# Scaling the selection matrix between two scans of the next step instead of at the end of the step

## The chip, the cores and the metric

One core of a Trainium2 chip runs the whole program. The metric is the device time of one launch in microseconds (us).

## What is computed

A block over x of 4 x 256 tokens of 256 features: a gated recurrence over the tokens, a differential attention with 16 heads on its output, a mixing and normalisation, and a feed-forward network in which each token goes to one of 8 experts with ternary weights. What matters here is the recurrence and the attention:

```python
gi = x @ W_ih + b_ih                    # per token, known in advance
gh = h @ W_hh + b_hh                    # per step, from the state
r = sigmoid(i_r + h_r); z = sigmoid(i_z + h_z)
n = tanh(i_n + r * h_n)
h = (1 - z) * n + z * h                 # 256 steps, one after the other
...
scores = q @ k * hd ** -0.5, causal; p = softmax(scores)
attn = p1 @ v - lam * (p2 @ v)
```

## The kernel before

The 256 steps of the recurrence are a chain, 8 of them to an iteration of a hardware loop. All other work until the end of the attention is laid between them. After each iteration its 8 tokens of 4 sequences are projected to queries, keys and values, and the attention of the iteration before is done in 8 units, one per step, each a sequence and half of the heads. A unit passes through the steps as a pipeline: scores (TensorE, line 1304), maxima (`maxima`, VectorE, one step lag 4), exponentials (ScalarE, line 607), the inverse of their sum (`inverse`, lag 5), Cm = selection matrix x inverse (`join`, line 927, lag 5), the weights turned with Cm (TensorE `turn`, line 1317, lag 6), a copy (ScalarE, line 614), the mixing product (TensorE `mix`, lines 1328 and 1329, lag 7), and the masked products and sums (`own_products`, `own_sums`, lag 8). With constants U = 8 and P = 128 keys in the first half, T = 256 in the second (L and Lp are the widths of this and the last iteration).

A step of the recurrence: TensorE has put the input gates into bank_R, bank_Z and bank_N (lines 1211, 1219, 1225, 1226: the input matmuls) and adds the products with the state hp (line 1248 reset and update, line 1276 candidate). VectorE scans the sums (line 860: rsum, zsum, nsum; in the second half the reset gate is scanned too, `packed`). ScalarE makes tanh of rsum (d0n, line 593), of zsum (tz, line 598) and of nsum (d1h, line 600). VectorE turns these into the new state: d0h (line 876), two scans hp and h (line 860), the low part hp (line 888, on which h_rdy tells TensorE and GpSimd that the state is there), and a copy (line 889). GpSimd makes the masked queries qb (line 500), the rotary products and sums of keys and queries (lines 473 to 486) and refills gates (line 458). In 24 iterations, 9 of them in the second half, the weights of an expert matrix are made ternary on the side (ScalarE lines 621, 624, 652).

Each engine works in the order in which its code is written, an iteration's function unrolled over its steps; engines meet at semaphores. On VectorE the order of a step in the second half is

```python
gates(v, s, packed)      # rsum (waits r_mm), zsum (waits z_mm), nsum (waits n_mm, r_act)
own_products; update; own_sums; state
(expert_scale, add_parts, add_values in some steps)
for lag, stage in ((L_E, inverse), (L_S, maxima), (L_E, join)): stage(...)
```

TensorE's order in a step is: state products for r, z and n; expert or projection work in some steps; score; turn (waits c_rdy); mix; input matmuls of the next step.

Of the kernel before, what the change touches and what calls it, by code (L numbers as in the profile page):

```python
# [13 lines left out]
P = 128  # L14
B, T, D = 4, 256, 256
# [57 lines left out]
def adaln_attn_ffn(nc, x, cond, W_ih, W_hh, b_ih, b_hh, Wq, Wk, Wv, Wo, lq1, lk1, lq2, lk2, ln_w, ln_b,  # L73
                   rms_w, Wk2, Wo2, gamma, beta, router, wg, wu, wd, consts, out):
    with ExitStack() as ctx:
# [266 lines left out]
        L_Q, L_S, L_E, L_T, L_O, L_P = 2, 4, 5, 6, 7, 8  # L342
        assert U == UNITS == 8

        def unit(n, lag, L, Lp):

            if n >= lag:
                return (n - lag, L) if L else None
            return (n - lag + UNITS, Lp) if Lp else None
# [5 lines left out]
        def counter(i):  # L355

            known = {}

            def value(k):
                if k not in known:  # L360
                    known[k] = i * U + k
                return known[k]
            return value
# [5 lines left out]
        def side_by_side(s, L, Lp):  # L369

            return L == T and not (Lp == P and s == 0)

        def past(eng, what, value):

            if not (isinstance(value, int) and value <= 0):
                eng.wait_ge(what, value)
# [371 lines left out]
        def _(dve):  # L748
            v = nc.vector
# [68 lines left out]
            def remainder(c):  # L818
                if c >= 4:
                    dve.wait_ge(g_p3, c - 3)  # L820
                dve.wait_ge(gi_rd, c + 1)
                STT(tb4(grem[:, c % 4]), tb4((bS, bA, bO, bP)[c % 4][:]), biasc[:, c % 6:c % 6 + 1], g_at(c)[:, :, :, 0],
                    ALU.add, ALU.subtract).then_inc(g_r1, 1)

            def third(c):
                dve.wait_ge(g_p2, c + 1)
                TT(g_at(c)[:, :, :, 2], tb4(grem[:, c % 4]), g_at(c)[:, :, :, 1], ALU.subtract).then_inc(g_p3, 1)
# [7 lines left out]
            def late_constants():  # L835

                dve.wait_ge(ld["late"], N_LATE)
                for k in range(2):
                    v.tensor_tensor_reduce(out=lamj[:, k], in0=lam8[:, 2 * k], in1=lam8[:, 2 * k + 1], scale=1.0,
                                           scalar=0.0, op0=ALU.mult, op1=ALU.add,  # L840
                                           accum_out=lams[:, k:k + 1]).then_inc(lam_d, 1)
                TS(lnwb[:], lnwb[:], 1.0 - LAMBDA_INIT, None, ALU.mult).then_inc(lam_rdy, 1)
                TT(wqr[:, 0], wqr[:, 0], wqr[:, 1], ALU.mult).then_inc(lam_rdy, 1)

            def lambda_selection():

                for c, dst in enumerate((wk2T, wo2T)):
                    dve.wait_ge(tr2_mm, c + 1)
                    v.tensor_copy(dst[:].rearrange("p k n -> p (k n)"), (bS, bA)[c][:]).then_inc(tr2_cp, 1)
                dve.wait_ge(tr2_mm, 3)  # L850
                v.tensor_copy(rT[:].rearrange("p k e -> p (k e)"), bO[:, 0:KC * E]).then_inc(tr2_cp, 1)
                dve.wait_ge(lam_e, 1)
                link(TT(lams[:, 4:5], lams[:, 3:4], lams[:, 2:3], ALU.subtract))
                link(TS(lams[:, 4:5], lams[:, 4:5], -LAMBDA_INIT, None, ALU.add))
                link(STT(lams[:, 5:6], C["odd"], lams[:, 4:5], C["even"], ALU.mult, ALU.add))
                link(TS(selL[:], C["sel"], lams[:, 5:6], None, ALU.mult))
# [5 lines left out]
            def gates(v, u, packed):  # L862

                if packed:
                    dve.wait_ge(r_mm, v(u + 1))
                    scan(rsum[:], d0z[:], bR[:, 0:24]).then_inc(r_sum, 1)
                dve.wait_ge(z_mm, v(u + 1))
                scan(zsum[:], d0z[:], bZ[:, 0:24]).then_inc(z_sum, 1)
                dve.wait_ge(n_mm, v(u + 1))
                dve.wait_ge(r_act, v(u + 1))  # L870
                scan(nsum[:], d0n[:], bN[:, 0:48]).then_inc(n_sum, 1)

            def update(v, u):

                dve.wait_ge(z_act, v(u + 1))
                TS(d0h[:, :, 2], tz[:], 0.5, -0.5, ALU.mult, ALU.add).then_inc(w_new, 1)  # L876

            def state(v, u):

                dve.wait_ge(n_act, v(u + 1))  # L880
                dve.wait_ge(w_new, v(u + 1))
                if u == 0:
                    dve.wait_ge(hist_rdy, v(1))
                scan(hp[:, u], d0h[:], flat(d1h[:])).then_inc(hi_new, 1)
                scan(h32[:, u % 2], d0h[:], flat(d1h[:])).then_inc(h_new, 1)
                dve.wait_ge(h_new, v(u + 1))
                dve.wait_ge(hi_new, v(u + 2))
                TT(hp[:, u, :, 1], h32[:, u % 2, :, 2], hp[:, u, :, 2], ALU.subtract).then_inc(h_rdy, 1)  # L888
                nc.vector.tensor_copy(d1h[:, :, 1:3],
                                      h32[:, u % 2, :, 2].unsqueeze(2).broadcast_to([P, 8, 2])).then_inc(hcp, 1)  # L890
# [5 lines left out]
            def add_parts(v):  # L896

                dve.wait_ge(proj_mm, v(0))
                past(dve, kv_rdy, v(-8))
                nc.vector.tensor_reduce(qkv[:, 0:4], parts[:, 0:4], AX_X, ALU.add).then_inc(qk_rd, U)  # L900

            def add_values(v):

                dve.wait_ge(qk_rd, v(0))
                past(dve, v_rdy, v(-8))
                nc.vector.tensor_reduce(qkv[:, 4:6], parts[:, 4:6], AX_X, ALU.add).then_inc(proj_rd, U)
                nc.vector.stream_shuffle(rot[:].rearrange("p m c -> p (m c)"),
                                         qkv[:, 0:4, :].rearrange("p m c -> p (m c)"), swap).then_inc(rot_rdy, U)
# [13 lines left out]
            def join(v, s, n, L):  # L922

                p = n % 2
                dve.wait_ge(rld, v(s - L_E - 7))
                past(dve, at_mm, v(s - L_E - 9))
                TT(Cm[:, p], selL[:], rl[:, p:p + 1].broadcast_to([P, 64]), ALU.mult).then_inc(c_rdy, 1)  # L927

            def own_products(v, s, n, L):

                dve.wait_ge(o_mm, v(s - L_P - 7))
                TT(om[:, n % 2], bO[:, 0:64].rearrange("p (h q) -> p h q", h=8),  # L932
                   C["hmask"].unsqueeze(2).broadcast_to([P, 8, U]), ALU.mult).then_inc(o_rd, 1)

            def own_sums(v, s, n, L):
                b, h = at_unit(n)
                dve.wait_ge(o_rd, v(s - L_P - 7))
                if n == 0:
                    past(dve, aa_rdy, v(-16))
                nc.vector.tensor_reduce(AT[:, h].rearrange("p (q b) -> p q b", b=B)[:, :, b],  # L940
                                        om[:, n % 2].rearrange("p h q -> p q h"), AX_X, ALU.add).then_inc(att_done, 1)
# [16 lines left out]

            def iteration(i, recurrence, L, Lp, w):
                v = counter(i)  # L960
                for s in range(U):
                    own = unit(s, L_P, L, Lp)
                    if recurrence:
                        gates(v, s, side_by_side(s, L, Lp))
                    if own:
                        own_products(v, s, *own)
                    if recurrence:
                        update(v, s)
                    if own:
                        own_sums(v, s, *own)  # L970
                    if recurrence:
                        state(v, s)
                        v(s + 3)
                    if isinstance(i, int) and i == 0:
                        if s < 6:
                            remainder(6 + s)
                        if 1 <= s < 7:
                            third(5 + s)
                        if s == 6:
                            late_constants()  # L980
                        if s == 7:
                            lambda_selection()
                    if w is not None and 2 <= s <= 6:
                        expert_scale(i, v, s, w)
                    if s == 1 and L:
                        add_parts(v)
                    if s == 2 and L:
                        add_values(v)
                    for lag, stage in ((L_E, inverse), (L_S, maxima), (L_E, join)):
                        un = unit(s, lag, L, Lp)  # L990
                        if un:
                            stage(v, s, *un)

            schedule(dve, iteration)


# [567 lines left out]
```

## Time and profile before

| | |
|---|---|
| median of 3 runs | 850.9 us (850.67 to 854.31) |
| the profiled execution | 853.61 us, span 851.6 us |
| TensorE matmul busy | 747.9 us, 88% of the span |
| TensorE weight loads busy | 648.3 us, 76% |
| VectorE busy | 685.5 us, 80% |
| ScalarE, GpSimd busy | 463.7 us, 278.2 us |
| mean granted TensorE clock | 0.936 of full speed |
| chain that ended last | PE 38%, DVE 37%, issue 11%, ACT 10% |

PE is TensorE's matmuls, PEld its weight loads, DVE VectorE, ACT ScalarE, POOL GpSimd, SP SyncE. Busy shares are means over the whole span; in the recurrence every engine waits for others in each step, so the order of single instructions says more than the shares. Neighbouring instructions of one engine can overlap in a profile, since one starts while the other still empties.

### The profile page before, as it was taken

To read this page: it belongs to the slowest core of one execution; us is meant where nothing else is said; L and a number is where in the kernel's file an instruction comes from. 1 tells how busy PE (TensorE), PEld (TensorE's weight loads), DVE (VectorE), ACT (ScalarE), POOL (GpSimd) and SP (SyncE) were. 2 spreads that over 40 slices of the span, in tenths; PEclk is the share of its full clock that TensorE was granted. 3 is DMA by queue.
4 is the path that set the end of the run, shared out by engine and by line. 5 is a ranking of instruction groups with operands and counts; after the bars stand their busy time and mean duration, and the time that the engine had idled before them with its cause. 6 is when DMAs were issued, how large, how long until landed. Compare 5 with 4: busy or idle time off the path is not lost.

```text
span 851.6 us, 38036 instructions
## 1 busy us (share of the span) xinstructions
PE 747.9 (88%) x12926; PEld 648.3 (76%) x12926; DVE 685.5 (80%) x3700; ACT 463.7 (54%) x1792; POOL 278.2 (33%) x692
## 2 busy tenths in 40 slices
PE   4366999999999999999999999999999999637986
PEld 2134899988999999888888888888899988425344
DVE  3845788888888888888888888888888886847795
ACT  2445366666666666666666666666555555315411
POOL 2330333343343334433333333333333332013430
PEclk9777599999999999999999999999999999765899
DMA  7100000000000000000000000000000000000000
GB/s 251 28 1 2 3 15 12 12 12 12 25 12 12 12 12 12 12 23 5 16 12 12 12 12 12 12 12 0 3 0 0 0 0 2 0 0 1 1 20 31
DMA packets 13185, 13.54 MB, mean 16 GB/s; under 512 B 2300, under 2 KB 12376, under 8 KB 13144
## 3 DMA queue, kind: packets, MB, share of 16 engines
q1 hardware_dynamic: 13144, 13.01, 4.9%
q8 instruction: 23, 0.38, 0.2%
q14 instruction: 18, 0.15, 0.1%
HBM read 11.96 MB, written 1.05 MB: 15 GB/s over the span
## 4 chain that ended last, share of the span: by engine, by line
PE 38%; DVE 37%; issue 11%; ACT 10%; DVEq 1%; DMA 1%; SPq 1%; POOL 0%; ACTq 0%; POOLq 0%
PE bank_R L1266 4%; DVE nsum L860 4%; PE bank_A L1317 4%; DVE hp L860 3%; PE bank_M L1304 3%; PE bank_P L1290 3%; ACT d0n L593 3%; PE bank_Z L1248 3%; DVE Cm L927 3%; DVE d0h L876 3%; PE bank_N L1276 2%; DVE h L860 2%; PE bank_S L1304 2%; DVE hp L888 2%; DVE nmx L914 2%
## 5 line engine op out<-in xcount | busy, mean ns | idle before, releaser
L500 POOL TENSOR_TENSOR qb<-qT,cf 128x128 f32<-128x128 f32 x256 | 119.9, 474 | 136.3 <-DVE hp L888 78.6
L1317 PE MATMUL bank_A<-Cm,pr 128*128 128x64 f32 x768 | 128.6, 276 | 0.3 <-ACT As L614 0.3
L1317 PEld LDWEIGHTS bank_A<-Cm,pr 128*128 128x128 f32 x768 | 106.3, 192 | 17.8 <-DVE Cm L927 1.7
L614 ACT COPY As<-bank_A 128x192 f32<-128x192 f32 (+1 forms) x256 | 87.6, 342 | 31.8 <-PE bank_A L1320 30.5
L860 DVE TENSOR_TENSOR_SCAN nsum<-d0n,bank_N 128x48 f32<-128x48 f32 x256 | 64.4, 252 | 35.8 <-ACT d0n L593 30.2
L1248 PE MATMUL bank_Z<-hp,whp 128*128 128x32 f16 x2048 | 93.0, 184 | 0.0
L1329 PE MATMUL bank_O<-As 128*128 128x64 f32 x512 | 92.3, 262 | 0.4 <-DVE om L932 0.2
L1266 PE MATMUL bank_R<-hp,whp 128*128 128x32 f16 x2192 | 84.6, 182 | 8.3 <-DVE hp L888 5.8
L1276 PE MATMUL bank_N<-hp,whp 128*128 128x16 f16 x2048 | 89.4, 173 | 0.0
L1329 PEld LDWEIGHTS bank_O<-As 128*128 128x128 f32 x512 | 78.4, 193 | 0.7 <-issue 0.7
L1266 PEld LDWEIGHTS bank_R<-hp,whp 128*128 128x128 f16 x2192 | 68.6, 96 | 12.8 <-DVE hp L888 9.2
L600 ACT ACTIVATE d1h<-nsum 128x8 f32<-128x8 f32 x256 | 55.7, 217 | 40.2 <-DVE nsum L860 38.2
L598 ACT ACTIVATE tz<-zsum 128x8 f32<-128x8 f32 x256 | 52.6, 206 | 45.3 <-DVE zsum L860 45.3
L1304 PE MATMUL bank_S<-ar_k,qb 128*128 128x128 f32 (+1 forms) x256 | 74.0, 371 | 3.3 <-POOL qb L500 3.2
L593 ACT ACTIVATE d0n<-rsum 128x8 f32<-128x8 f32 x119 | 25.8, 216 | 86.8 <-DVE rsum L860 86.8
L1304 PE MATMUL bank_M<-ar_k,qb 128*128 128x128 f32 (+1 forms) x256 | 72.9, 367 | 0.0
L927 DVE TENSOR_TENSOR Cm<-selL,rl 128x64 f32<-128x64 f32 x256 | 71.8, 280 | 0.0
L1320 PE MATMUL bank_A<-cf,ar_v 128*128 128x128 f32 x256 | 71.7, 280 | 0.0
L888 DVE TENSOR_TENSOR hp<-h,hp 128x8 f16<-128x8 f32 x256 | 47.1, 184 | 29.6 <-DVE h L860 0.2
L1248 PEld LDWEIGHTS bank_Z<-hp,whp 128*128 128x128 f16 x2048 | 70.5, 96 | 0.0
L1276 PEld LDWEIGHTS bank_N<-hp,whp 128*128 128x128 f16 x2048 | 69.7, 96 | 0.0
L940 DVE TENSOR_REDUCE AT<-om 128x8 f32<-128x64 f32 x256 | 68.6, 268 | 1.2
(348 smaller groups left out, 2161.1 us busy)
## 6 DMA issues: line engine op xcount, KB each, us to landing
ar_att<-in_L_ffn_wg SPq DMA_DIRECT2D x8, 256.0 KB, 2.6
ar_att<-in_L_ffn_wu SPq DMA_DIRECT2D x8, 256.0 KB, 2.6
ar_att<-in_L_ffn_wd SPq DMA_DIRECT2D x8, 256.0 KB, 2.6
xtb<-in_x SPq DMA_DIRECT2D x4, 256.0 KB, 5.3
out<-ar_v SPq DMA_DIRECT2D x32, 32.0 KB, 1.8
ar_whh<-in_L_cond_W_hh SPq DMA_DIRECT2D x1, 768.0 KB, 4.5
ar_wih<-in_L_cond_W_ih SPq DMA_DIRECT2D x1, 768.0 KB, 7.4
cf<-in_consts SPq DMA_DIRECT2D x1, 571.0 KB, 5.2
```

What stands on the lines that cost most here:

```text
L500: g.tensor_tensor(qb[:, n % 4], qT[:, h, :, b].unsqueeze(1).broadcast_to([P, SM, U]), C["qmask"].unsqueeze(2).broadcast_to([P, SM, U]), AL ...
L614: a.copy(As[:, p, 0:w], bA[:, 0:w]).then_inc(at_cp, 1)
L860: scan = lambda o, d0, d1: nc.vector.tensor_tensor_scan(flat(o), flat(d0), d1, 0.0, ALU.mult, ALU.add)
L927: TT(Cm[:, p], selL[:], rl[:, p:p + 1].broadcast_to([P, 64]), ALU.mult).then_inc(c_rdy, 1)
L940: nc.vector.tensor_reduce(AT[:, h].rearrange("p (q b) -> p q b", b=B)[:, :, b], om[:, n % 2].rearrange("p h q -> p q h"), AX_X, ALU.add).t ...
L1248: last = mm(to[:, :, :, 0:2], w(g, m, k, wp), h[:, k, :, 1:3].unsqueeze(1).broadcast_to([P, wide // 8, B, 2]), start=False, stop=(k == KC ...
L1266: last = mm(copies(bR, wide // B)[:, :, o:o + B], w(0, m, k, wp), h[:, k, :, part].unsqueeze(1).broadcast_to([P, wide // B, B]), start=Fal ...
L1276: last = mm(bN[:, o:o + 24].rearrange("p (b d c) -> p b d c", d=2, c=3)[:, :, :, 0:2], w(2, m, k, wp), h[:, k, :, 1:3].unsqueeze(2).broadc ...
L1304: mm(bank[:, 0:L], qb[:, n % 4].rearrange("p h q -> p (h q)"), kT[:, h, b, 0:L], start=True, stop=False, skip_group_check=True)
L1317: mm(bA[:, c * 64:(c + 1) * 64], pr[:, n % 2, c * P:(c + 1) * P], Cm[:, n % 2], start=True, stop=True)
L1320: nc.tensor.transpose(bA[:, o:o + P], vT[:, h, b, L - P:L], ident).then_inc(at_mm, 1)
L1329: mm(bO[:, 0:64], As[:, n % 2, w:w + P], As[:, n % 2, w - 64:w], start=(L == P), stop=True).then_inc(o_mm, 1)
```

## The change

In the iterations whose attention is 256 keys wide, and in those that finish them, VectorE no longer issues the join at the end of a step. It issues the same instruction for the same unit in the next step, behind zsum and before nsum. In the first of these iterations the first step has none, since the iteration before has done it in the old place. The first half is as it was.

```diff
                 dve.wait_ge(z_mm, v(u + 1))
                 scan(zsum[:], d0z[:], bZ[:, 0:24]).then_inc(z_sum, 1)
+
+            def candidate(v, u):
+
                 dve.wait_ge(n_mm, v(u + 1))
                 dve.wait_ge(r_act, v(u + 1))
                 scan(nsum[:], d0n[:], bN[:, 0:48]).then_inc(n_sum, 1)
...
                 v = counter(i)
+                late = L == T or (L == 0 and Lp == T)
                 for s in range(U):
                     own = unit(s, L_P, L, Lp)
                     if recurrence:
                         gates(v, s, side_by_side(s, L, Lp))
+                    un = unit(s, L_T, L, Lp)
+                    if un and late and not (s == 0 and Lp == P):
+                        join(v, s - 1, *un)
+                    if recurrence:
+                        candidate(v, s)
                     if own:
                         own_products(v, s, *own)
...
                         un = unit(s, lag, L, Lp)
-                        if un:
+                        if un and not (stage is join and late):
                             stage(v, s, *un)
```

VectorE's order in the middle of an iteration of the second half, before (one step's end and the next one's start):

```order
L920 RECIPROCAL rl<-lsum 128x1 [waits ex]
L914 TENSOR_REDUCE nmx<-bank_M 128x1 [waits ex,s_mm]
L927 TENSOR_TENSOR Cm<-selL,rl 128x64 [waits at_mm,rld]
L860 SCALAR_TENSOR_TENSOR rsum<-d0z,bank_R 128x24 [waits r_mm]
L860 SCALAR_TENSOR_TENSOR zsum<-d0z,bank_Z 128x24 [waits z_mm]
L860 SCALAR_TENSOR_TENSOR nsum<-d0n,bank_N 128x48 [waits r_act,n_mm]
L932 TENSOR_TENSOR om<-bank_O,cf 128x64 [waits o_mm]
```

And in the change (lines behind the new function have moved by 3):

```order
L923 RECIPROCAL rl<-lsum 128x1 [waits ex]
L917 TENSOR_REDUCE nmx<-bank_M 128x1 [waits ex,s_mm]
L860 SCALAR_TENSOR_TENSOR rsum<-d0z,bank_R 128x24 [waits r_mm]
L860 SCALAR_TENSOR_TENSOR zsum<-d0z,bank_Z 128x24 [waits z_mm]
L930 TENSOR_TENSOR Cm<-selL,rl 128x64 [waits at_mm,rld]
L860 SCALAR_TENSOR_TENSOR nsum<-d0n,bank_N 128x48 [waits r_act,n_mm]
L935 TENSOR_TENSOR om<-bank_O,cf 128x64 [waits o_mm]
```

Cm has gone from in front of rsum to in front of nsum. The second place is the first step of an iteration, in the change:

```order
L923 RECIPROCAL rl<-lsum 128x1 [waits ex]
L915 REGISTER_ALU
L917 TENSOR_REDUCE nmx<-bank_S 128x1 [waits ex,s_mm]
L860 SCALAR_TENSOR_TENSOR rsum<-d0z,bank_R 128x24 [waits r_mm]
L860 SCALAR_TENSOR_TENSOR zsum<-d0z,bank_Z 128x24 [waits z_mm]
L376 REGISTER_ALU [waits rld]
L930 TENSOR_TENSOR Cm<-selL,rl 128x64 [waits at_mm]
L860 SCALAR_TENSOR_TENSOR nsum<-d0n,bank_N 128x48 [waits r_act,n_mm]
```

There a register operation for the wait has moved along with Cm.

## Rows read from the trace of the kernel before

**Rows 1.** Busy time by window: PE, PEld, DVE, ACT, POOL (count), PEclk, DMA, GB/s

```profile
444.90:551.10 106.20, 104.39 (x1812) 93.83 (x1811) 89.14 (x561) 64.67 (x271) 36.04 (x100) 1.00 0.04 12
643.34:663.44 20.10, 19.81 (x362) 18.12 (x358) 17.15 (x109) 10.91 (x49) 7.07 (x20) 1.00 0.00 0
```

**Rows 2.** Group of Cm on VectorE, 444.9 to 551.1 us: busy us, mean ns, idle before

```profile
L927 DVE TENSOR_TENSOR Cm<-selL,rl 128x64 f32<-128x64 f32 x40 | 11.8, 295 | 0.0
```

**Rows 3.** Timeline of VectorE, step a: start us, duration us, instruction, [idle before <- releaser]

```profile
485.76 0.42 DVE L914 TENSOR_REDUCE nmx<-bank_M 128x1 f32<-128x256 f32 x1
486.10 0.22 DVE L927 TENSOR_TENSOR Cm<-selL,rl 128x64 f32<-128x64 f32 x1
486.23 0.20 DVE L860 TENSOR_TENSOR_SCAN rsum<-d0z,bank_R 128x24 f32<-128x24 f32 x1
486.35 0.18 DVE L860 TENSOR_TENSOR_SCAN zsum<-d0z,bank_Z 128x24 f32<-128x24 f32 x1
486.78 0.25 DVE L860 TENSOR_TENSOR_SCAN nsum<-d0n,bank_N 128x48 f32<-128x48 f32 x1 [0.26 <-ACT d0n L593]
```

**Rows 4.** Timeline of VectorE, Cm and rsum in steps b, c, f and g

```profile
488.68 0.45 DVE L927 TENSOR_TENSOR Cm<-selL,rl 128x64 f32<-128x64 f32 x1
489.06 0.19 DVE L860 TENSOR_TENSOR_SCAN rsum<-d0z,bank_R 128x24 f32<-128x24 f32 x1
...
491.59 0.42 DVE L927 TENSOR_TENSOR Cm<-selL,rl 128x64 f32<-128x64 f32 x1
491.93 0.19 DVE L860 TENSOR_TENSOR_SCAN rsum<-d0z,bank_R 128x24 f32<-128x24 f32 x1
...
499.77 0.38 DVE L927 TENSOR_TENSOR Cm<-selL,rl 128x64 f32<-128x64 f32 x1
500.07 0.19 DVE L860 TENSOR_TENSOR_SCAN rsum<-d0z,bank_R 128x24 f32<-128x24 f32 x1
...
502.25 0.25 DVE L927 TENSOR_TENSOR Cm<-selL,rl 128x64 f32<-128x64 f32 x1
502.42 0.19 DVE L860 TENSOR_TENSOR_SCAN rsum<-d0z,bank_R 128x24 f32<-128x24 f32 x1
```

**Rows 5.** Timeline of TensorE's matmuls, start of step a and of step e

```profile
485.42 0.18 PE L1226 MATMUL bank_N<-gblk,SI 128*128 128x24 bf16 x1
485.62 0.37 PE L1248 MATMUL bank_R<-hp,whp 128*128 128x32 f16 x8
485.84 0.36 PE L1248 MATMUL bank_Z<-hp,whp 128*128 128x32 f16 x8
...
496.55 0.18 PE L1226 MATMUL bank_N<-gblk,SI 128*128 128x24 bf16 x1
496.57 0.36 PE L1248 MATMUL bank_R<-hp,whp 128*128 128x32 f16 x8
```

**Rows 6.** Groups of weight loads, 444.9 to 551.1 us (two), then 636 to 700 us

```profile
L1328 PEld LDWEIGHTS bank_O<-As,v 128*128 128x128 f32 x81 | 12.4, 192 | 2.3 <-issue 2.0
...
L1248 PEld LDWEIGHTS bank_R<-hp,whp 128*128 128x128 f16 x320 | 10.7, 96 | 4.1 <-DVE hp L888 1.2
...
L1248 PEld LDWEIGHTS bank_R<-hp,whp 128*128 128x128 f16 x192 | 6.4, 96 | 1.5 <-DVE hp L888 0.7
```

**Rows 7.** Timeline of ScalarE, step h

```profile
504.61 0.81 ACT L621 ACTIVATE ar_att<-ar_att,wlim,wsi 128x512 f32<-128x512 f32 x1 [0.38 <-DVE wsi L951]
505.33 0.20 ACT L593 ACTIVATE d0n<-rsum 128x8 f32<-128x8 f32 x1
```

**Rows 8.** Timeline of GpSimd, steps f and g

```profile
499.66 0.41 POOL L473 TENSOR_TENSOR rp<-qkv,cf 128x128 f32<-128x128 f32 x1 [5.36 <-DVE rot L907]
...
501.40 0.32 POOL L486 TENSOR_TENSOR qT<-rp 128x64 f32<-128x64 f32 x1
501.96 0.88 POOL L500 TENSOR_TENSOR qb<-qT,cf 128x128 f32<-128x128 f32 x2 [0.24 <-DVE hp L888]
```

**Rows 9.** Timeline of weight loads: turn in a, turn in f, score in g

```profile
486.75 0.53 PEld L1317 LDWEIGHTS bank_A<-Cm,pr 128*128 128x128 f32 x4
...
500.20 0.52 PEld L1317 LDWEIGHTS bank_A<-Cm,pr 128*128 128x128 f32 x4 [0.17 <-DVE Cm L927]
...
502.47 0.30 PEld L1304 LDWEIGHTS bank_S<-ar_k,qb 128*128 128x128 f32 x2
```

## The prediction

> **What bounds the kernel now.** I read first the windows, to see which engines share a loop iteration: in the second half (iterations with 256 keys) TensorE is busy for 104.39 of 106.20 us and VectorE for 89.14, at full granted clock (1.00, the 2.4 GHz level) [rows 1]. Both are candidates, so the groups and the timeline have to say which one ends last in a step. One iteration is eight steps of the recurrence; 106.20 us hold five of those that also prepare an expert's weights, so 21.24 us each; eight steps without expert work last 20.10 [rows 1].
>
> A step is a loop between three engines: VectorE writes the state, TensorE multiplies it (reset, update, candidate), VectorE scans the reset sums, ScalarE takes their tanh, VectorE scans the candidate sums, ScalarE takes a tanh, VectorE makes the next state. The timeline of VectorE shows what stands in this loop [rows 3]. Reset matmuls end at 485.99 (485.62 + 0.37 [rows 5]) and their scan could start some 0.06 us later; it starts at 486.23, because the maxima (485.76) and then Cm, the scaling of the selection matrix (486.10), are ahead of it in program order. Cm starts when VectorE is free for the next instruction; without it rsum would be there. So Cm costs the loop the distance from its start to that of rsum: 0.13 us here. Then VectorE stands still: zsum starts at 486.35 with 0.18 us, nsum at 486.78 after 0.26 us of idle that ScalarE's tanh ends. That is the hole into which Cm goes.
>
> I call the eight steps from 485.4 us on a to h. Their distances from Cm to rsum are 0.13 (a), 0.38 (b), 0.34 (c), 0.30 (f) [rows 3, 4]; d, e and h repeat a with 0.13 or 0.14, g has 0.17. **Sum: 1.72 us of 21.24.** In b, c and f Cm takes 0.38 to 0.45 us where it takes 0.22 in a [rows 3, 4], because GpSimd works beside it (f: its product from 499.66 lies over Cm from 499.77 [rows 8]); over 40 steps the mean is 295 ns [rows 2].
>
> **What the change does, part by part.** It adds and removes no instruction and no DMA: the join issues none, and no queue of SP or GpSimd is passed. VectorE gets Cm between zsum and nsum. Its waits (rld, at_mm) have long been met there, since the reciprocal is now four instructions back. At an iteration's start one register operation sits in front of Cm; it fell in the chain before and falls in the hole now, so I cost it at nothing. Behind Cm are queued nsum, and through it the whole loop; c_rdy is waited for by TensorE's transposing products alone.
>
> *Gain.* rsum moves forward by 1.72 us per iteration at most. What is late next takes part of it back:
> - h: the first rounding of expert weights occupies ScalarE from 504.61 for 0.81 us; the tanh of the reset gate starts at 505.33, as soon as ScalarE lets it, so an earlier rsum is worth nothing. Minus 0.13 [rows 7].
> - c to e: TensorE multiplies the projections. Into e its reset matmul follows the last input matmul by 0.02 us (496.55, 496.57): no margin. In a the same distance is 0.20, a margin of 0.18 [rows 5]; c has about the same and can use only that much of its 0.34. d's 0.13 comes back in e, where VectorE was the later one. Minus 0.17 in all.
> - g: GpSimd's work on the queries (501.96, 0.88 us [rows 8]) now lies over Cm. Where rsum follows its matmuls at once, zsum has to wait for the update matmuls, 0.22 us behind the reset ones (485.84 against 485.62 [rows 5]). Cm starts 0.12 after zsum, as zsum follows rsum in a, that is at rsum + 0.34. The next instruction starts 0.13 to 0.14 later without GpSimd, 0.30 to 0.38 with it [rows 3, 4]: rsum + 0.48, or about + 0.66. nsum stands at rsum + 0.55 for ScalarE's sake. So nothing is lost in an undisturbed step, and 0.11 in g.
> - b and f together 0.05, since GpSimd overlaps part of Cm there too.
>
> 1.72 - 0.13 - 0.17 - 0.11 - 0.05 = **1.26 us per iteration with expert work**, and there are 9 of them in this half: 11.3 us. TensorE allows this: 40 steps hold 4.1 us of idle ahead of reset matmuls and 2.3 ahead of the mixing products, 1.28 per iteration, and the waits for Cm add 0.17 [rows 6, 9], 1.45 together.
>
> The five iterations without expert work have the same loop, but TensorE's idle ahead of reset matmuls is 1.5 us in 24 steps (192 loads, eight a step) [rows 6], 0.50 per iteration. It has another small one before the mixing products, which wait for VectorE and so come forward with it; I estimate 0.25, half of what the five expert iterations show per iteration (2.3/5). That is 0.75 at most; I take 0.55, as the walk through c to e leaves about as much unused: 2.8 us. The first iteration of this half has the change in its last seven steps and other work besides: 0.9, an estimate from seven eighths of 1.26 less its own transposes. Sum 15.0 us.
>
> *Loss.* No row before shows Cm between the scans. From below it costs nothing, as worked out for a; from above, if nsum cannot start before Cm ends, it stands at rsum + 0.34 + 0.22, 0.01 late in a clean step, or at + 0.72 in a disturbed one (Cm of 0.38, b and f), 0.17 late. There are 119 such nsums; I take 0.02 us each, near the lower end since most steps are clean: 2.4 us. The upper bound, 0.17 in each, is 20 us.
>
> **Forecast: 15.0 - 2.4 = 12.6 us off.** The profiled execution's own time is 853.61 (span 851.6); it would be 841.0. The median of the runs is 850.9, 2.7 lower, so I predict 838.3, rounded 838.
>
> **Rivals.**
> 1. *TensorE becomes the bound at once.* It is busy for 98% of the windows, and c to e follow it already. In g the first score product waits for GpSimd's queries: the key and query sums of f run without a stop until about 501.7, and the queries follow 0.24 us later for GpSimd's own reason [rows 8]; they do not move when f gets 0.3 shorter, so the product that loads at 502.47 [rows 9] would come 0.3 us later within its step. If TensorE has no room for that in g and h, 0.3 goes, and with half of the rest behind the projections an iteration keeps 0.5: 9 x 0.5 = 4.5 us and nothing without experts, 846.4. Against it: h is held by ScalarE anyway, so there the delay hides. Chance 0.11 together with rival 4.
> 2. *Slower: TensorE now waits for Cm.* The transposing products load at 486.75 in a, 1.13 after the first reset matmul (485.62 [rows 5, 9]). Cm would be done at reset + 0.43 + 0.34 + 0.22 = 0.99 in a clean step, with some 0.06 to hear of it: 0.08 to spare. It decides from the point at which Cm ends later than 1.07. In f TensorE waited 0.17 us for a Cm stretched by GpSimd [rows 9]; a Cm of 0.45 gives reset + 1.22, and a wait of 0.15 to 0.17. Were this so in all 119 steps, with TensorE the bound, it would cost 20 us against a gain of 12.6: 858. The Trainium skill ("GPSIMD Engine Reference", Specifications) has GpSimd share its SBUF interfaces with VectorE, with contention where a VectorE instruction has two SBUF inputs, as Cm has; this trace agrees in b, c and f. Against the rival: the queries run from the state on for some 0.5 us (step f to g aside), and Cm moves from 0.5 to 0.8 us after the state, out of their way in most steps. Chance 0.04.
> 3. *Instructions on VectorE do not overlap around Cm.* Then Cm starts only when zsum ends, 0.18 behind its start (0.18 us [rows 3]) in place of 0.12, and nsum only when Cm ends: rsum + 0.22 + 0.18 + 0.22 = 0.62, which is 0.07 late in each of 119 steps, 8.3 us in place of the 2.4 charged: 5.9 less gain, 844. Against it: rsum starts 0.13 after Cm, though Cm lasts 0.22 [rows 3]. Chance 0.08. The Trainium skill ("VectorE: DVE Perf Modes", The DRAIN you can't avoid) states such a rule, that the next operation does not issue until the pipeline of the one before is empty, and names exceptions.
> 4. *The change does little*, because the maxima are what rsum waits for. Against it: they are done when Cm starts, the distance counted above begins there. It only sets how far the gain goes; included in the range.
>
> **How the numbers follow.** Forecast 0.77, rival 3 0.08, rival 1 with what else ends within half a per cent (rival 4) 0.11, rival 2 0.04. Low end: TensorE's idle used up, 9 x 1.45 + 5 x 0.75 + 1.2 = 18.0 us without loss, 832.9, and 1 us for other waits: 832. High end: rival 1, 846. A measurement here tells about 0.5%, 4.3 us, from no change; faster means under 846.6. So faster 0.85 (forecast and rival 3), same 0.11, slower 0.04.
>
> **What would show it.** In the profile after: rsum right behind the maxima, 0.43 to 0.50 after the reset matmuls in d, e, g and h; Cm with a start between zsum and nsum and near 0.22 us in most steps, its mean under 295 ns; nsum still 0.55 to 0.60 after rsum, its idle down from 0.26 to about 0.1; iterations of 20.1 and 19.7 us in place of 21.24 and 20.10; h unchanged in length; the idle of TensorE ahead of reset matmuls smaller, TensorE busier. I am wrong in the sizes if nsum moves to rsum + 0.7, and wrong in the cause if rsum moves forward and the iteration keeps its length, with waits ahead of L1317 or of the score products.

## The result, and the profile after

The changed kernel takes 838.99 us (median of 4 runs, 838.52 to 842.43); the kernel before takes 851.99 beside it. The ratio is 0.9845 with an interval of 0.9811 to 0.9879, which is 13 us less, with 10.3 to 16.1 inside the interval. Predicted were 838 us, 832 to 846. Timed again in a later set it gave 836.89 against 852.86, a ratio of 0.9804 (0.9750 to 0.9858).

A profile's whole span is a coarse measure here: the parts that the change leaves alone differ by some us from one profile to the next. The 119 steps that the change touches can be measured by themselves, from the first nsum of the second half to the last one of the recurrence. In the timeline of VectorE before (start us, duration us, instruction):

```profile
387.93 0.25 DVE L860 TENSOR_TENSOR_SCAN nsum<-d0n,bank_N 128x48 f32<-128x48 f32 x1
...
696.98 0.25 DVE L860 TENSOR_TENSOR_SCAN nsum<-d0n,bank_N 128x48 f32<-128x48 f32 x1 [0.26 <-ACT d0n L593]
```

and after:

```profile
388.63 0.25 DVE L860 TENSOR_TENSOR_SCAN nsum<-d0n,bank_N 128x48 f32<-128x48 f32 x1
...
681.88 0.25 DVE L860 TENSOR_TENSOR_SCAN nsum<-d0n,bank_N 128x48 f32<-128x48 f32 x1
```

309.05 us became 293.25, 15.8 less (293.65 in the profile of the second run, 15.4 less). I call this the **stretch**, and give it for every kernel below. What the launch as a whole gained less than this in the first profile is in the rest: from the last nsum to the end of the span it took 158.5 us in place of 154.6, but 154.3 in the second profile, so nothing lasting.

Inside one iteration with expert work the timeline of VectorE after shows the steps f, g, and the rsum of each step on to the next f:

```profile
474.33 0.19 DVE L860 TENSOR_TENSOR_SCAN rsum<-d0z,bank_R 128x24 f32<-128x24 f32 x1
474.45 0.20 DVE L860 TENSOR_TENSOR_SCAN zsum<-d0z,bank_Z 128x24 f32<-128x24 f32 x1
474.57 0.20 DVE L930 TENSOR_TENSOR Cm<-selL,rl 128x64 f32<-128x64 f32 x1
474.88 0.25 DVE L860 TENSOR_TENSOR_SCAN nsum<-d0n,bank_N 128x48 f32<-128x48 f32 x1
...
476.62 0.20 DVE L860 TENSOR_TENSOR_SCAN rsum<-d0z,bank_R 128x24 f32<-128x24 f32 x1
...
479.21 0.20 DVE L860 TENSOR_TENSOR_SCAN rsum<-d0z,bank_R 128x24 f32<-128x24 f32 x1 [0.25 <-PE bank_R L1257]
...
481.20 0.42 DVE L917 TENSOR_REDUCE nmx<-bank_M 128x1 f32<-128x256 f32 x1
481.55 0.19 DVE L860 TENSOR_TENSOR_SCAN rsum<-d0z,bank_R 128x24 f32<-128x24 f32 x1
481.66 0.20 DVE L860 TENSOR_TENSOR_SCAN zsum<-d0z,bank_Z 128x24 f32<-128x24 f32 x1
481.78 0.20 DVE L930 TENSOR_TENSOR Cm<-selL,rl 128x64 f32<-128x64 f32 x1
482.09 0.25 DVE L860 TENSOR_TENSOR_SCAN nsum<-d0n,bank_N 128x48 f32<-128x48 f32 x1
...
494.27 0.19 DVE L860 TENSOR_TENSOR_SCAN rsum<-d0z,bank_R 128x24 f32<-128x24 f32 x1
```

From rsum of f (474.33) to the next (494.27) are 19.94 us, where the iteration took 21.24. In step a (481.20 on) rsum follows the maxima at 0.35, where Cm stood before; Cm starts between zsum and nsum and takes 0.20, and nsum still comes 0.54 after rsum, as in [rows 3] (0.55). The hole has taken Cm without a trace on the candidate path. In h the row of rsum shows something that was not there before: VectorE waits 0.25 us for TensorE's reset products.

The groups of VectorE in the window 444.9 to 551.1 us after (busy us, mean ns, idle before) answer to [rows 2]:

```profile
L860 DVE TENSOR_TENSOR_SCAN nsum<-d0n,bank_N 128x48 f32<-128x48 f32 x42 | 10.6, 253 | 3.2 <-ACT d0n L593 0.3
L930 DVE TENSOR_TENSOR Cm<-selL,rl 128x64 f32<-128x64 f32 x42 | 9.0, 215 | 0.0
```

Cm's mean fell from 295 to 215 ns, since GpSimd's work now hardly holds it up (in g, where it still meets the queries, it takes 0.25 us). Idle ahead of nsum is 3.2 us in 42 steps, 0.08 each, in place of 0.26. Of TensorE's weight loads the group that answers to [rows 6], and the waits of the same window (engine, line, waited for: us, times, longest):

```profile
L1257 PEld LDWEIGHTS bank_R<-hp,whp 128*128 128x128 f16 x336 | 11.2, 96 | 0.5
```

```profile
PEld bank_S L1313 <- POOL qb L500: 1.4, 5, 0.3
```

TensorE's idle ahead of the reset products fell from 4.1 us in 40 steps to 0.5 in 42. In e, f and h they now start 0.59, 0.30 and 0.39 us after the state is written, behind TensorE's own work (before in e alone, 0.43); in the other steps they still start 0.05 us after it, as before, but TensorE is hardly idle in front of them. So **the bound has gone over to TensorE**, which x6 below tests, and the only wait inside its stream that the profile still names is that for GpSimd's queries, 0.28 us once an iteration, in step g.

The length of each step from the end of one hp (line 888, 891 after) to the next, medians over the eight iterations with expert work of each profile:

| step | before | after | change | the prediction's sum |
|---|---|---|---|---|
| a | 2.39 | 2.28 | -0.11 | -0.13 |
| b | 2.82 | 2.44 | -0.38 | -0.36 |
| c, d, e | 8.18 | 7.76 | -0.42 | -0.44 |
| f | 2.83 | 2.62 | -0.22 | -0.28 |
| g | 2.56 | 2.25 | -0.31 | -0.06 |
| h | 2.48 | 2.59 | +0.11 | 0.00 |

(For b and f the table splits the 0.05 that the prediction charged to both.) The steps add up to 1.33 less by the table and 1.27 by the sum; g and h were wrong, with opposite signs.

### The profile page after: what moved, and what is told of

Its sections match the earlier page's. It is cut to its first block, busy times and chain, and to the rows that moved or that the text cites. A ratio compares the mean times of both kernels' runs of the same rounds, so it can differ in the third digit from the quotient of the medians.

```text
span 840.4 us, 38036 instructions
## 1 busy us (share of the span) xinstructions
PE 741.0 (88%) x12926; PEld 647.6 (77%) x12926; DVE 687.3 (82%) x3700; ACT 473.3 (56%) x1792; POOL 278.3 (33%) x692
## 4 chain that ended last, share of the span: by engine, by line
PE 62%; DVE 21%; ACT 7%; issue 5%; POOL 2%; SPq 1%; DMA 1%; DVEq 0%; POOLq 0%; ACTq 0%
PE bank_A L1326 8%; PE bank_M L1313 6%; PE bank_S L1313 5%; PE bank_Z L1257 4%; PE bank_R L1275 4%; PE bank_O L1338 4%; PE bank_N L1285 4%; PE bank_P L1299 4%; PE bank_R L1257 3%; PE bank_A L1329 3%; PE bank_O L1337 2%; PE bank_R L1224 2%; DVE hp L860 2%; DVE nsum L860 2%; DVE ar_x L1008 2%
## 5 line engine op out<-in xcount | busy, mean ns | idle before, releaser
L473 POOL TENSOR_TENSOR rp<-qkv,cf 128x128 f32<-128x128 f32 x32 | 13.9, 434 | 160.2 <-DVE rot L910 160.2
L930 DVE TENSOR_TENSOR Cm<-selL,rl 128x64 f32<-128x64 f32 x256 | 63.6, 248 | 0.1
```

## The experiments

All were timed in 3 rounds beside the kernel before. The ratio is to it, and compares better than the medians, since the kernel before had 852.0 to 854.8 us in the four sets; the stretch is from each kernel's own profile.

| kernel | median us | ratio (interval) | stretch us |
|---|---|---|---|
| the change | 838.99 | 0.9845 (0.9811 to 0.9879) | 293.25 |
| the change again (y4) | 836.89 | 0.9804 (0.9750 to 0.9858) | 293.65 |
| x2, two Cm, old place | 883.04 | 1.0330 (1.0280 to 1.0380) | 335.84 |
| x3, two Cm, new place | 843.99 | 0.9896 (0.9833 to 0.9959) | 300.32 |
| x4, Cm behind nsum | 857.74 | 1.0038 (1.0008 to 1.0067) | 310.18 |
| x5, thin Cm, old place | 849.60 | 0.9962 (0.9934 to 0.9990) | 304.88 |
| x1, both halves | 838.69 | 0.9801 (0.9732 to 0.9871) | 294.03 |
| x6, inverse moved too | 837.53 | 0.9818 (0.9742 to 0.9894) | 292.84 |
| x8, queries' sum first | 836.20 | 0.9799 (0.9726 to 0.9873) | 295.32 |
| x9, x6 and x8 | 835.71 | 0.9785 (0.9716 to 0.9854) | 294.66 |
| y1, x8 in the first half alone | 834.33 | 0.9777 (0.9731 to 0.9823) | 293.38 |
| y2, y1 and x6 | 835.51 | 0.9805 (0.9756 to 0.9855) | 292.20 |
| y3, all but step f | 840.88 | 0.9839 (0.9783 to 0.9895) | 294.97 |

### Twice the work at the old place, and at the new

x2 and x3 put the same product once more, into a spare tile, ahead of Cm:

```diff
+                if twice:
+                    TT(spare[:], selL[:], rl[:, p:p + 1].broadcast_to([P, 64]), ALU.mult)
                 TT(Cm[:, p], selL[:], rl[:, p:p + 1].broadcast_to([P, 64]), ALU.mult).then_inc(c_rdy, 1)
```

> The kernel before, with a second product of Cm's size (into a spare tile) right ahead of Cm at the old place, in the second half. If what Cm costs at the end of a step is the distance to rsum (1.72 us per iteration), a second one costs 0.13 in a clean step and 0.3 beside GpSimd, where TensorE is not the bound: 1.2 to 1.7 us per iteration, 15 to 22 us in all, 852 + 18 = 870. If Cm at the old place was hidden behind TensorE, nothing: 852.

> The changed kernel, with the same second product ahead of Cm between zsum and nsum. By my sum the hole holds one Cm and 0.07 us more; the second moves nsum to rsum + 0.62 in place of 0.55 and Cm to reset + 1.13, so that the transposing products wait by about 0.06: 0.07 to 0.13 in each of 119 steps, 8 to 15 us over 839, about 850. If the hole were wide enough for two, 839; if instructions did not overlap (rival 3) 0.22 each, 865.

A second Cm at the end of the step lengthened the stretch by 26.8 us, 0.23 a step; the same product in the hole by 7.1 us, 0.06 a step. So the place is what costs, and the end of the step is on the path. x2 cost more than expected. Its clean steps follow the theory (rsum moved by 0.13 to 0.14 in five of eight steps), but f, where both products met GpSimd, grew by 0.61 us, of which 0.37 is rsum's, and g by 0.36; there the transposing products now waited for Cm too. x3 cost less than the lower end of what was expected. The timeline of VectorE of x3 has a clean and a disturbed step:

```profile
483.28 0.19 DVE L861 TENSOR_TENSOR_SCAN rsum<-d0z,bank_R 128x24 f32<-128x24 f32 x1
483.48 0.25 DVE L932 TENSOR_TENSOR spare<-selL,rl 128x64 f32<-128x64 f32 x1
483.66 0.21 DVE L933 TENSOR_TENSOR Cm<-selL,rl 128x64 f32<-128x64 f32 x1
483.82 0.25 DVE L861 TENSOR_TENSOR_SCAN nsum<-d0n,bank_N 128x48 f32<-128x48 f32 x1
...
496.10 0.20 DVE L861 TENSOR_TENSOR_SCAN rsum<-d0z,bank_R 128x24 f32<-128x24 f32 x1
496.42 0.38 DVE L932 TENSOR_TENSOR spare<-selL,rl 128x64 f32<-128x64 f32 x1
496.72 0.44 DVE L933 TENSOR_TENSOR Cm<-selL,rl 128x64 f32<-128x64 f32 x1
497.08 0.24 DVE L861 TENSOR_TENSOR_SCAN nsum<-d0n,bank_N 128x48 f32<-128x48 f32 x1
```

In the first, nsum comes 0.54 after rsum even with two products ahead of it: the hole holds two. In the second it comes 0.98 after. What x3 costs is nearly all in such steps: f became 0.24 and g 0.37 longer than in the change, and TensorE's transposing products waited there for Cm too (0.32 and 0.44 us in the iteration shown).

### Cm one place later

```diff
-                    if un and late and not (s == 0 and Lp == P):
-                        join(v, s - 1, *un)
                     if recurrence:
                         candidate(v, s)
+                    if un and late and not (s == 0 and Lp == P):
+                        join(v, s - 1, *un)
```

> The changed kernel with Cm one place later, behind nsum. The candidate path is then free of it, but Cm is done only at reset + 0.43 + 0.55 + 0.12 + 0.22 = 1.32, 0.25 us after TensorE wants it in a clean step. If that wait counts (rival 2), TensorE loses 0.1 to 0.25 in most steps: 12 to 25 us over 839, 851 to 864. If TensorE's idle ahead of the reset matmuls absorbs it, 839 to 842.

857.74 us; the stretch is 16.9 longer than the change's, 0.14 a step, and with 310.18 as long as before. The waits of x4, 444.9 to 551.1 us:

```profile
PEld bank_A L1326 <- DVE Cm L930: 11.9, 29, 0.6
```

TensorE waits 11.9 us in some 40 steps for Cm, in 29 of them, 0.41 each. So the wait of rival 2 is there. But the edit does a second thing, which the expectation left out: behind nsum Cm stands in front of d0h, which the new state needs. The timeline of VectorE of x4:

```profile
475.75 0.25 DVE L860 TENSOR_TENSOR_SCAN nsum<-d0n,bank_N 128x48 f32<-128x48 f32 x1 [0.26 <-ACT d0n L593]
475.92 0.20 DVE L930 TENSOR_TENSOR Cm<-selL,rl 128x64 f32<-128x64 f32 x1
476.04 0.22 DVE L935 TENSOR_TENSOR om<-bank_O,cf 128x64 f32<-128x64 f32 x1
476.17 0.30 DVE L879 TENSOR_SCALAR d0h<-tz 128x8 f32<-128x8 f32 x1
```

d0h starts 0.42 us after nsum, where it starts 0.28 to 0.29 after it in the change. From nsum to the end of hp it takes 1.32 us in place of 1.18 in a, b, d, e and h, 1.45 in place of 1.27 in c and f, and 1.53 in place of 1.23 in g: 1.35 us in all, while an iteration became only 1.14 longer (19.94 to 21.08). That alone is enough for what x4 costs. What TensorE's wait for Cm costs by itself is not shown; x4 shows that one place later Cm is on the path of the state again.

### A thin Cm at the old place

The join cut to 2 of its 64 columns in the second half (the other 62 keep old values).

```diff
-                TT(Cm[:, p], selL[:], rl[:, p:p + 1].broadcast_to([P, 64]), ALU.mult).then_inc(c_rdy, 1)
+                TT(Cm[:, p, 0:wide], selL[:, 0:wide], rl[:, p:p + 1].broadcast_to([P, wide]), ALU.mult).then_inc(c_rdy, 1)
```

> The kernel before, with the join cut to 2 of its 64 columns at the old place in the second half (62 columns of Cm are left out and keep old values), so that an instruction stays there but little work. If Cm's time in front of rsum is the cause, most of it goes: 1.72 less some 0.06 for each of 8 instructions, less what ScalarE and TensorE keep (0.30), 0.9 to 1.0 us per iteration, 852 - 12 = 840. If the place of the instruction and not its length counted, 852.

This missed: 849.6 us, and a stretch of 304.88, only 4.2 less than before, where 12 were expected. The timeline of VectorE of x5, Cm in four steps that follow one another, from b on:

```profile
442.99 0.40 DVE L927 TENSOR_TENSOR Cm<-selL,rl 128x2 f32<-128x2 f32 x1
...
445.85 0.35 DVE L927 TENSOR_TENSOR Cm<-selL,rl 128x2 f32<-128x2 f32 x1
...
448.45 0.15 DVE L927 TENSOR_TENSOR Cm<-selL,rl 128x2 f32<-128x2 f32 x1
...
451.24 0.15 DVE L927 TENSOR_TENSOR Cm<-selL,rl 128x2 f32<-128x2 f32 x1
```

An undisturbed Cm of 2 columns takes 0.15 us, where 64 take 0.22. Beside GpSimd it takes 0.35 to 0.40 in these rows and 0.32 in f, where the full one takes 0.42 to 0.45 and 0.38 [rows 4]. The distance to rsum was 0.07 in four steps and 0.11 in g, but still 0.25 to 0.32 in b, c and f: 1.22 us per iteration are left of the 1.72, and an iteration became 0.33 shorter (21.25 to 20.92). What costs in those steps is less Cm's own work than that it stands there while GpSimd runs an instruction: a product in c and f, in b a copy (gblk, line 458). Cm ends 0.01 us after GpSimd's instruction with 2 columns, and 0.07 to 0.08 after it with 64. So even a Cm of 2 columns did not bring what the move brought.

### Where the bound is now

x1 moves the join in the first half too; x6 takes the inverse as well out of the end of the step, between rsum and zsum.

```diff
-                late = L == T or (L == 0 and Lp == T)
+                late = True
...
-                    if un and late and not (s == 0 and Lp == P):
+                    if un and late:
```

```diff
                     scan(rsum[:], d0z[:], bR[:, 0:24]).then_inc(r_sum, 1)
+                if un:
+                    inverse(v, u - 1, *un)
                 dve.wait_ge(z_mm, v(u + 1))
```

> The changed kernel with Cm between zsum and nsum in the first half too. There ScalarE reads the reset sums itself, VectorE's nsum has hardly any idle ahead of it (5.5 us in 106 steps against 10.7 in 40 of the second half), and VectorE's own row of instructions is the loop: the order of Cm and zsum changes nothing. Expected: 839, as the change, within 2 us. If a hole existed there as in the second half, 0.15 x 120 = 18 us less, 821.

> The changed kernel, with the inverse as well moved out of the end of the step, between rsum and zsum. After the change TensorE's idle ahead of reset matmuls is 0.5 us in 43 steps in place of 4.1 in 40. If TensorE now sets the length of the steps, more room on VectorE is worth nothing: 839, at most 2 less. If VectorE were still the bound, some 0.07 in each step and 0.3 to 0.4 in the two steps whose inverse waits for ScalarE: 1 us per iteration, 14 less, 825.

Both came out as the change: 838.69, and 837.53 with a stretch 0.4 shorter. In the first half the place of Cm is a matter of indifference: between 150 and 380 us VectorE of x1 waits 19.9 us ahead of zsum for TensorE's update products, where it waited 0.2 us before with Cm in front of zsum. In the second half rsum came sooner after the state, by 0.43 us in c and by 0.03 to 0.06 in a, b and f. The 0.40 that c gained were lost in d (0.39 longer), where the reset products now start 0.44 us after the state in place of 0.05, behind TensorE's own work; only the 0.03 and 0.06 of a and b remained in an iteration with expert work, and those without were no shorter.

### The one wait inside TensorE's stream

x8 has GpSimd sum the queries ahead of the keys, so that the first masked queries need not wait for its last sum; y1 does so in the first half alone; x9 and y2 add x6 to them.

```diff
             def rope_sums(i, v):
...
+                g.tensor_tensor(qT[:].rearrange("p s t b -> p s (t b)"), rp[:, 0, 0:KC], rp[:, 1, 0:KC],
+                                ALU.add).then_inc(kv_rdy, 2)
                 for s in range(KC):
...
-                g.tensor_tensor(qT[:].rearrange("p s t b -> p s (t b)"), rp[:, 0, 0:KC], rp[:, 1, 0:KC],
-                                ALU.add).then_inc(kv_rdy, 2)
-                pool.wait_ge(kv_rdy, v(0))
+                pool.wait_ge(kv_rdy, v(-6))
```

> The changed kernel, with GpSimd's sum of the queries ahead of those of the keys, so that the first masked queries need not wait for its own last sum. In both halves the first score product of an iteration waits 0.3 us for these queries (4.0 us in 13 times in the first half, 1.4 in 5 in the second). They come 0.24 earlier. If this wait counts, up to 0.24 in each of 15 iterations of the first half and 0.1 to 0.24 in 14 of the second (where ScalarE holds the next step): 3 to 6 us less, 834. If another engine hides it, 839.

> Both of the two last together. With TensorE as the bound it equals the queries alone, 834; if VectorE is the bound once the queries come in time, it is better than both, 820 to 830.

> The changed kernel with the sum of the queries first in the iterations of the first half only. In both halves it gained 0.24 us in each iteration of the first half, and lost 0.26 in those of the second, where the queries then ran over VectorE's copy of the state (503 ns in place of 160). So 14 x 0.24 = 3.4 us off the change, and iterations of 19.9 and 19.5 us in the second half kept. If the second half's loss came from something that the first half hands on, the iterations of 20.2 stay.

> The same, with the inverse between rsum and zsum in the second half as well. TensorE is the bound there, so the inverse brings nothing: equal to the kernel with the queries alone within 1 us. If VectorE still counts in some steps, 1 to 3 less.

In the first half it works as expected: an iteration takes 18.5 us from nsum to nsum in place of 18.8. In the second it does harm: most iterations with expert work take 20.27 us in place of 19.94, and the stretch is 2.1 longer than the change's. The timelines of VectorE and of GpSimd of x8, at the end of step f:

```profile
450.10 0.24 DVE L891 TENSOR_TENSOR hp<-h,hp 128x8 f16<-128x8 f32 x1
450.25 0.50 DVE L892 COPY d1h<-h 128x16 f32<-128x16 f32 x1
450.67 0.14 DVE L951 TENSOR_SCALAR wmean<-wsum 128x1 f32<-128x1 f32 x1
```

```profile
450.12 0.20 POOL L485 COPY maskb<-trib 128x16 bf16 x1
450.27 0.89 POOL L500 TENSOR_TENSOR qb<-qT,cf 128x128 f32<-128x128 f32 x2
```

The queries now start at 450.27, just as VectorE copies the state, and that copy of 0.16 us takes 0.50; rsum stands behind it, and g became 0.26 longer. Before that, in f, the scan of h met GpSimd's sum of the keys and took 0.34 us in place of 0.18 (449.64 in the same timeline), and f became 0.20 longer. h gave back 0.14. GpSimd comes sooner and hits instructions that the step waits for. y1, which leaves the second half alone, keeps the stretch (293.38) and the first half's gain; it has the lowest time, 834.33, but beside the change on the same chip (836.89) the intervals overlap, so that of the 2.6 us between them only the 0.24 per iteration of the profiles is shown. x9 and y2 say again that the inverse brings at most 1.2 us.

### Why g is short

```diff
+                    kept = recurrence and s == 3
-                    if un and late and not (s == 0 and Lp == P):
+                    if un and late and not kept and not (s == 0 and Lp == P):
                         join(v, s - 1, *un)
...
-                        if un and not (stage is join and late):
+                        if un and not (stage is join and late and not (recurrence and s == 2)):
```

> The changed kernel, with the join of step f alone at the old place. f then takes 2.83 us again in place of 2.62. Theory: in the change g is short (2.25 in place of 2.56) because GpSimd's queries and refill, which start from f's rotary work, fall later against g and leave VectorE's d0h alone (161 ns in place of 408); with f long again they meet it again, g returns to 2.4 to 2.56, and an iteration loses 0.3 to 0.5 us in all, less what h gives back (it is 0.11 longer in the change): 14 x 0.3 = 4 us, 843. Rival: g is short from its own Cm's move, stays at 2.25, and an iteration loses 0.1 to 0.2, 841.

> The changed kernel once more, as the measure for its neighbours on this chip: 0.9845 of the kernel before, 839.

My theory fell. With f at 2.90 us again, g took 2.28, nearly as short as in the change (2.25), and an iteration took 20.13, 0.19 more: the rival's numbers. What g gains it gains from its own Cm's move. Before, the timeline of VectorE in g had:

```profile
502.96 0.26 DVE L860 TENSOR_TENSOR_SCAN nsum<-d0n,bank_N 128x48 f32<-128x48 f32 x1 [0.26 <-ACT d0n L593]
...
503.25 0.41 DVE L876 TENSOR_SCALAR d0h<-tz 128x8 f32<-128x8 f32 x1
```

and that of GpSimd:

```profile
502.79 0.42 POOL L458 COPY gblk<-ar_gates 128x288 bf16 x1
503.17 0.45 POOL L500 TENSOR_TENSOR qb<-qT,cf 128x128 f32<-128x128 f32 x1
```

d0h, the small product that the state waits for, met the third queries of GpSimd and took 0.41 us; it ended with them. In y3 with the same neighbours it came 0.13 us sooner against them (timelines of VectorE and GpSimd of y3):

```profile
459.10 0.24 DVE L860 TENSOR_TENSOR_SCAN nsum<-d0n,bank_N 128x48 f32<-128x48 f32 x1
...
459.37 0.16 DVE L879 TENSOR_SCALAR d0h<-tz 128x8 f32<-128x8 f32 x1
```

```profile
459.03 0.42 POOL L458 COPY gblk<-ar_gates 128x288 bf16 x1
459.42 0.46 POOL L500 TENSOR_TENSOR qb<-qT,cf 128x128 f32<-128x128 f32 x1
```

It starts 0.05 us ahead of the queries, beside GpSimd's copy, which ends 0.08 us after its start, and takes 0.16. So in y3 as in the change g gains twice from Cm's move: rsum comes 0.15 us sooner after the state, and because of that d0h is no longer held, which makes the rest of the step, from nsum on, 0.16 to 0.17 shorter.

That it is the queries alone which hold d0h does not follow. In one of the nine iterations with expert work of the changed kernel's profile, and in two of the second profile, GpSimd's copy held it just as long (timelines of VectorE and GpSimd after):

```profile
517.34 0.46 DVE L879 TENSOR_SCALAR d0h<-tz 128x8 f32<-128x8 f32 x1
```

```profile
517.34 0.42 POOL L458 COPY gblk<-ar_gates 128x288 bf16 x1
```

In the change the two start within 0.01 us of each other in g; in the other eight iterations d0h took 0.16. The iterations in which it was held are the ones that took 20.18 and 20.19 us in place of 19.94.

## Why the prediction was right or wrong

- *What bounds, and what Cm costs at the end of the step.* Right: 0.23 us a step for a second one there (x2), 0.06 in the hole (x3). Of the 1.72 us per iteration 1.33 by the table above were gained, 1.26 forecast. The nine iterations with expert work went from 191.69 to 180.10 us from nsum to nsum, 11.6 less, against 11.3.
- *TensorE keeps c to e to 0.44.* Right: 0.42. The 1.33 gained come near the 1.45 that the prediction gave as TensorE's limit, and its idle of 0.5 us in 42 steps and x6 agree with that.
- *g: Cm beside GpSimd's queries costs 0.11.* Wrong: this step of the sum failed. Cm took 0.25 there and nsum came 0.55 after rsum (476.94, 477.17 and 476.62 in the timeline after); in y3, 0.32 and 0.57. Both times one of GpSimd's two products for the queries was running when Cm started and ended before it did, so that the distance of 0.30 to 0.38 that I took was too long for it here. On top of that d0h no longer met the third queries, which the sum had not looked at. g gained 0.31 in place of 0.06.
- *b and f.* b gained 0.38, where the sum had 0.36. f gained 0.22 in place of 0.28: rsum came 0.31 sooner, but the scan hp then met GpSimd's sum of the keys and took 0.28 us in place of 0.20.
- *h: worth nothing.* Wrong in size: h became 0.11 longer. Rival 1 had named where it begins: the first score product in g waits for queries that do not come sooner. It waited 0.28 us, and TensorE came 0.33 us later to the reset products of h (0.39 after the state, not 0.05). That delay reached the step over ScalarE (its timeline after):

```profile
478.51 0.37 ACT L614 COPY As<-bank_A 128x256 f32<-128x256 f32 x1 [0.34 <-PE bank_A L1329]
478.78 0.82 ACT L621 ACTIVATE ar_att<-ar_att,wlim,wsi 128x512 f32<-128x512 f32 x1
479.50 0.20 ACT L593 ACTIVATE d0n<-rsum 128x8 f32<-128x8 f32 x1
```

The copy of the turned weights now waits for TensorE, the rounding stands behind it and starts 0.38 us after the state in place of 0.24, and the tanh starts 0.72 after the rounding, as before (504.61 and 505.33 [rows 7]). The late reset products alone would have let it start some 0.06 sooner, an estimate: it comes 0.29 after rsum here and 0.23 to 0.24 in steps in which nothing holds it. In x8, where the queries come sooner, the rounding is back at 0.24 and h takes 2.45 us in place of 2.59. As rival 1 said, the wait is there; as I held against it, most of it hides. g and h together gained 0.20, where 0.06 was forecast.
- *Iterations without experts, 0.55.* Too small: four of them went from 80.69 to 77.77 us from nsum to nsum, 0.73 each, which is the 0.75 that I had as TensorE's limit.
- *The first iteration, 0.9.* It gained 0.72 in its own eight steps from nsum to nsum (19.00 to 18.28).
- *The loss of 0.02 for each nsum.* Not there: nsum comes 0.54 to 0.56 after rsum in all steps but h (0.60, 0.62 before), as before to within 0.02, and a clean hole holds two Cms (x3). The 0.02 was a choice between 0.01 for a clean step and 0.17 for a disturbed one; no disturbed step of the change came near 0.17.
- So 15.0 of gain, less 2.4 of loss, stand against 15.8 and no loss in the stretch. The 12.6 agree with the 13.0 of the timed runs partly by luck: the timed ratio of the second set gives 16.0, and the two intervals overlap from 0.9811 to 0.9858, which is 12.1 to 16.1 us.
- *Rival 2* did not come to be. x4 makes TensorE wait 0.41 us for Cm in 29 of some 40 steps, but it puts Cm in front of d0h as well, so it does not show what that wait costs. *Rival 3*, instructions that do not overlap: in x3 the spare product, Cm and nsum start 0.18 and 0.16 apart though they last 0.25 and 0.21, so neighbours do overlap here. The Trainium skill ("VectorE: DVE Perf Modes", The DRAIN you can't avoid) states the rule and adds that a next operation which is not held starts earlier; these rows are of the second kind. *Rival 4*, that the maxima are what rsum waits for, did not come to be either: rsum follows their start by 0.35 us in a where it was 0.47.

## What to carry to other kernels

In a loop that several engines share, an instruction that nobody waits for yet belongs into the hole in which its engine waits for another engine, not in front of the instruction that the loop waits for; but not in front of the next instruction that the loop waits for, which here was one place further. What such an instruction costs is the distance to its successor, not its own time, and where another engine disturbs it, making it smaller hardly helps. After the move, look at once at which engine has no idle left: more room on the old one was worth 0.4 to 1.2 us of the stretch.

## What the runs showed that was not expected

- The stretching of a VectorE instruction by GpSimd goes little with its size: Cm of 2 columns took 0.32 to 0.40 us where it was held and 0.15 alone, of 64 columns 0.38 to 0.45 and 0.22. It ended with GpSimd's instruction, 0.01 and 0.07 to 0.08 us after it. The Trainium skill ("GPSIMD Engine Reference", Specifications) names the instructions that contend, those with two SBUF inputs or in a two-port mode; the two-input Cm agrees with it. d0h and the state's copy (0.16 us, 0.41 to 0.46 and 0.50 when held) have a single input; whether they run in such a mode no trace here shows. GpSimd's products and its copy gblk both held VectorE's instructions.
- Bringing GpSimd's work forward by 0.24 us helped in the first half (18.8 to 18.5 us per iteration) and cost 0.3 us per iteration in the second, where it ran over a scan and the copy of the state.
